# Softmax of a local attention: the subtraction of the row maximum moved from VectorE into the exponentials of ScalarE

**Profiler page.** One profiled execution on the slowest core, in us unless ns is written; L12 is line 12 of the kernel. 1 busy time (PEld: TensorE's weight loads), 2 busy tenths in 40 slices (PEclk: granted clock), 3 DMA queues, 4 the chain that ended last, 5 costly groups with the idle time before them and its releaser, 6 DMA issues. The chain is left out here.

```text
span 778.6 us, 20220 instructions; the slowest of 8 cores (773.3 to 778.6 us)
## 1 busy us (share of the span) xinstructions
PE 627.8 (81%) x7800; PEld 399.6 (51%) x7800; DVE 604.0 (78%) x1302; ACT 442.7 (57%) x853; POOL 430.5 (55%) x515
## 2 busy tenths in 40 slices
PE   9207679899989998999899899977466878795994
PEld 6106246465656565655556465645233445563563
DVE  4997578989989989898889899965778666653445
ACT  2020367768767868787777768763255645572220
POOL 2000888788877887988688788831354151500000
PEclk8757679999999999999999999997569989898898
DMA  4810000000600141043105100010050000000000
GB/s 109 216 42 0 0 26 26 26 26 26 166 26 26 49 141 50 2 110 92 38 24 146 47 27 26 27 45 5 16 165 1 2 1 1 2 2 1 1 0 15
DMA packets 34401, 34.01 MB, mean 44 GB/s; under 512 B 6657, under 2 KB 26882, under 8 KB 34306
## 3 DMA queue, kind: packets, MB, share of 16 engines
q1 hardware_dynamic: 33584, 32.37, 15.2%
q10 hardware_dynamic: 722, 0.35, 0.3%
HBM read 21.44 MB, written 0.26 MB: 28 GB/s over the span
## 5 line engine op out<-in xcount | busy, mean ns | idle before, releaser
L818 POOL TENSOR_TENSOR stack_rn<-stack_ss,all_neg_half 128x8 f32<-128x8 f32 x96 | 161.4, 1685 | 24.0 <-DVE stack_ss L1060 23.9
L824 POOL TENSOR_TENSOR stack_t<-stack_qc,stack_sinq 128x256 f32<-128x256 f32 x192 | 138.3, 742 | 39.0 <-ACT stack_qc L862 31.8
L928 PE MATMUL stack_q_ps<-early_wqk,stack_XT 128*128 128x512 f32 x192 | 103.2, 632 | 5.8 <-DVE stack_qk L1079 5.8
L875 ACT COPY early_QK<-stack_tr_ps 128x512 f32<-128x512 f32 x96 | 56.9, 593 | 31.0 <-PE stack_tr_ps L940 30.7
L1060 DVE TENSOR_REDUCE stack_ss<-stack_sq 128x8 f32<-128x512 f32 x96 | 65.1, 678 | 7.5 <-ACT stack_sq L858 7.4
L858 ACT ACTIVATE stack_sq<-stack_q_ps 128x512 f32<-128x512 f32 x96 | 57.0, 609 | 21.7 <-PE stack_q_ps L928 21.7
L940 PEld LDWEIGHTS stack_tr_ps<-all_first_ident,stack_qk 128*128 128x128 f32 x384 | 45.6, 144 | 44.4 <-DVE stack_qk L1079 22.2
L940 PE MATMUL stack_tr_ps<-all_first_ident,stack_qk 128*128 128x128 f32 x384 | 62.0, 285 | 7.4 <-ACT early_QK L875 3.7
L888 ACT COPY early_PT<-stack_s_ps 64x512 f32<-64x512 f32 x96 | 55.9, 582 | 10.6 <-PE stack_s_ps L964 8.0
L829 POOL TENSOR_TENSOR stack_t<-stack_t 128x512 f32<-128x512 f32 x48 | 61.0, 1270 | 0.0
L862 ACT COPY stack_qc<-stack_q_ps 128x512 f32<-128x512 f32 x96 | 57.0, 594 | 6.2 <-PE stack_q_ps L928 4.5
(11 more groups left out here) (327 smaller groups left out, 1514.8 us busy)
## 6 DMA issues: line engine op xcount, KB each, us to landing
stack_V<-stack_V SPq DMA_DIRECT2D x24, 384.0 KB, 3.5
early_wqk<-in_wqkv SPq DMA_DIRECT2D x12, 512.0 KB, 6.6
early_wv<-in_wqkv SPq DMA_DIRECT2D x6, 512.0 KB, 9.3
early_wo<-in_wo SPq DMA_DIRECT2D x6, 512.0 KB, 11.1
early_w<-in_w SPq DMA_DIRECT2D x6, 341.0 KB, 9.6
stack_V<-stack_V SPq DMA_DIRECT2D x24, 64.0 KB, 3.2
early_w<-in_w SPq DMA_DIRECT2D x6, 192.0 KB, 7.9
late_moe_w_g<-in_moe_w_g SPq DMA_DIRECT2D x1, 1024.0 KB, 10.6
```

Source lines behind the costliest of these rows:

```text
L818: pool.tensor_tensor(rn[:, n, :], ss[:, n, :], neg_half[:, 0:8], ALU.pow).then_inc(rn_made.sem, 1)
L824: last = pool.tensor_tensor(o, x, s, ALU.mult)
L875: copy(QK[:, :, 2 * g:2 * g + 2, W + t * P:W + (t + 1) * P], tr_ps[:].rearrange("p (z c) x -> p z c x", z=2)) \
L928: mm(bank(i, step, n)[:], hT(n % 2), wqk[:, p, n // 2].rearrange("p c n -> p (c n)"), start=True, stop=True) \
```

**Timings so far.**

- time, median of 3 runs: 787.3 us (781.48 to 826.82)
- the profiled execution: its own time: 780.54 us
- the profiled execution: span of its slowest core: 778.6 us
- TensorE matmul busy: 627.8 us (81%)
- VectorE busy: 604.0 us (78%)
- ScalarE busy: 442.7 us (57%)
- GpSimd busy: 430.5 us (55%)
- line L1096, once per turn, 12 times: first and last start: 135.4 and 538.1 us
- ACT_TABLE_LOAD at L879 and at L901 (exponential, GELU), 12 each: 1283 ns each

**Computes.**

```python
for i in range(DEPTH):                       # DEPTH = 6
    x = attn_layer(shift_tokens(x), ...) + x
    x = ffn_layer(shift_tokens(x), ...) + x

# inside attn_layer: 16 heads of 64, windows of 32 queries, each sees 64 keys
sim = jnp.einsum('bhwie,bhwje->bhwij', bq, bk2) * QK_SCALE
sim = jnp.where(mask, -jnp.finfo(sim.dtype).max, sim)
attn = jax.nn.softmax(sim, -1)
out = jnp.einsum('bhwij,bhwje->bhwie', attn, bv2)
```

**Patch.** VectorE's step "shift" becomes "top": it makes the negated maximum and no longer subtracts. ScalarE's step "exp" makes eight activations of 64 columns, each with its column of `top` as bias, in place of one of 512 columns. VectorE's step now waits for the exponentials of the turn before, since `top` is read by them. The times in AT, and with them the order of the steps of all engines, are new; the first two score tiles of a turn now stand several microseconds earlier.

```diff
-        PERIOD = 34.473
+        PERIOD = 33.959
         AT = {
...
-            "v": (26.915, 33.613, 39.058, 42.051),
-            "vkeep": (29.301, 34.669, 40.929, 43.107),
-            "scores": (25.295, 40.651),
-            "shift": (27.968, 32.585, 42.153, 43.483),
-            "exp": (32.755, 34.029, 43.597, 45.027),
-            "sum": (34.745, 36.3, 44.813, 46.368),
-            "pT": (36.633, 38.023, 46.536, 48.156),
-            "pTkeep": (37.469, 38.719, 47.437, 48.792),
-            "move": (35.312, 43.75),
-            "pv": (44.731, 47.076, 50.064, 51.044),
+            "v": (23.624, 29.809, 30.669, 39.049),
+            "vkeep": (27.781, 31.651, 37.551, 40.696),
+            "scores": (21.434, 37.299),
+            "top": (23.292, 24.532, 39.132, 40.322),
+            "exp": (24.31, 30.811, 39.856, 41.176),
+            "sum": (25.737, 31.801, 41.527, 43.082),
+            "pT": (27.543, 33.519, 43.249, 44.805),
+            "pTkeep": (32.621, 34.361, 44.065, 45.441),
+            "move": (32.294, 41.339),
+            "pv": (36.219, 40.009, 46.713, 47.693),
...
                 elif step == "exp":
-                    act.wait_ge(*p_shifted(i, n + 1))
-                    nc.scalar.activation(s_ps[n % 2][:], s_ps[n % 2][:], ACT.Exp).then_inc(p_exp.sem, 1)
+                    act.wait_ge(*top_made(i, n + 1))
+                    for g in range(8):
+                        group = s_ps[n % 2][:, g * 2 * W:(g + 1) * 2 * W]
+                        last = nc.scalar.activation(group, group, ACT.Exp, bias=top[:, n, g:g + 1])
+                    last.then_inc(p_exp.sem, 1)
...
-                elif step == "shift":
+                elif step == "top":
                     dve.wait_ge(*s_made(i, n // HALVES + 1))
-                    red(top[:, n, :], keys(s_ps[n % 2][:]), op=ALU.max, axis=X_AXIS).then_inc(top_made.sem, 1)
-                    dve.wait_ge(*top_made(i, n + 1))
-                    tt(keys(s_ps[n % 2][:]), keys(s_ps[n % 2][:]), bc(top[:, n, :], 2, 2 * W), ALU.subtract).then_inc(p_shifted.sem, 1)
+                    dve.wait_ge(*p_exp(i - 1, n + 1))
+                    red(top[:, n, :], keys(s_ps[n % 2][:]), op=ALU.max, axis=X_AXIS, negate=True).then_inc(top_made.sem, 1)
```

More of the change, by code:

```diff
@@ L689, in layer_stack @@
         (proj_made, sq_made, qc_made, ss_made, rn_made, t1_made, t2_made, added, pool_added, scaled, flip_made, qkT_kept,
-         v_made, v_kept, v_moved0, v_moved1, s_made, p_shifted, p_exp, p_scaled, pT_made, pT_kept,
+         v_made, v_kept, v_moved0, v_moved1, s_made, p_exp, p_scaled, pT_made, pT_kept,
          o_made, oT_kept, y_made, x_added, xf_made, var_made, rstd_made, xn_made, xnT_made, xnT_kept,
@@ L694, in layer_stack @@
             t2_made=CHUNKS, added=CHUNKS - len(POOL_ADDS), pool_added=len(POOL_ADDS), scaled=CHUNKS, flip_made=CHUNKS, qkT_kept=CHUNKS,
-            v_made=4, v_kept=4, v_moved0=16 * 2, v_moved1=16 * 2, s_made=OCTS, p_shifted=SPLITS, p_exp=SPLITS,
+            v_made=4, v_kept=4, v_moved0=16 * 2, v_moved1=16 * 2, s_made=OCTS, p_exp=SPLITS,
             p_scaled=SPLITS, pT_made=SPLITS, pT_kept=SPLITS, o_made=PARTS, oT_kept=PARTS, y_made=1, x_added=1,
@@ new lines, in layer_stack @@
+            "proj": (0, 0.86, 7.13, 8.43, 11.286, 15.254, 20.254, 24.925),
+            "square": (2.122, 3.102, 8.186, 14.182, 15.652, 16.78, 21.78, 28.261),
+            "copy": (1.652, 4.072, 8.676, 9.636, 13.222, 16.31, 21.31, 27.311),
+            "ss": (2.779, 3.976, 11.268, 15.444, 16.914, 20.25, 22.7, 30.416),
+            "root": (3.7, 6.69, 12.3, 16.848, 18.458, 21.448, 26.358, 31.172),
+            "cos": (3.371, 6.963, 11.86, 14.839, 16.309, 17.506, 25.132, 31.008),
+            "sin": (2.32, 5.31, 9.54, 10.92, 13.91, 20.068, 24.978, 27.979),
@@ new lines, in layer_stack @@
+            "add": (4.568, 8.3, 12.584, 15.608, 19.178, 23.738, 27.851, 32.782),
+            "scale": (5.773, 10.678, 14.04, 18.588, 20.842, 28.456, 29.046, 34.186),
+            "flip": (7.99, 12.146, 14.814, 19.814, 23.184, 29.219, 33.079, 35.679),
+            "keep": (9.146, 13.692, 17.27, 20.45, 23.82, 32.131, 33.871, 36.571),
+            "v": (23.624, 29.809, 30.669, 39.049),
+            "vkeep": (27.781, 31.651, 37.551, 40.696),
+            "scores": (21.434, 37.299),
+            "top": (23.292, 24.532, 39.132, 40.322),
@@ new lines, in layer_stack @@
+            "exp": (24.31, 30.811, 39.856, 41.176),
[4 more added lines that the diff above has]
+            "pv": (36.219, 40.009, 46.713, 47.693),
+            "okeep": (38.501, 46.691, 48.631, 49.121),
+            "out": (50.173,),
+            "xadd": (53.879,),
+            "xflip": (55.073,),
+            "stats": (55.559,),
+            "rstd": (57.017,),
@@ L742, in layer_stack @@
+            "xn": (57.851,),
+            "xnflip": (58.664,),
+            "xnT": (59.14,),
+            "up": (59.782, 60.642, 61.978),
+            "gelu": (60.89, 62.71, 63.09),
+            "hh": (61.42, 63.595, 63.985),
+            "down": (65.588,),
+            "xdone": (67.315,),
+            "tables": (-0.273,)}
         AT["weights"] = (max(AT["move"]) + 0.1,)
```

**Effect.** Change in run time: +3.4%.

The kernel takes 810.8 us after the change (810.81 to 812.61 in 4 runs). The ratio to the kernel before is 1.034, with a 95% interval of 1.027 to 1.041: slower by 3.4%. (Two of the four runs of before, 826.82 and 799.58 us, fell in a slower state of the chip and are left out of the ratio, which sets means of 811.3 and 784.4 us side by side.) The profiled execution has a span of 810.6 us on its slowest core, against 778.6 us before. The granted clock of that core is 0.912 over the span, against 0.902, so TensorE's clock doesn't explain the loss.

The account below looks back on a forecast made before the run. TensorE was taken to set the stack's pace, about 35.0 of 36.6 us per turn, VectorE close behind. A gain of 6 to 8 us, from 780 to 787 us before, gave 777 us, range 763 to 792 us.

Parts of the forecast that it names:

- the small exponentials would cost about 0.2 us each, 1.6 us per tile: ScalarE's softmax step: 64 columns with a bias alone estimated at 0.2 us, eight at 1.6 us, replacing one of 0.59 us.
- The forecast of 4 us more per turn: ScalarE's softmax steps: eight small exponentials add 1.0 us per step, 4 us per turn.
- ScalarE, at 32.6 us per turn, would stay under TensorE's 35.0 us: Stack, per turn of 36.6 us: ScalarE rises from 28.6 to about 32.6 us, still under TensorE's about 35.0 us.
- VectorE's 2.8 us per turn would shorten TensorE's waits in part: Stack: dropping four subtractions of 0.70 us takes 2.8 us per turn off VectorE, partly shortening the transposes' waits.
- the new order would give about 6 us: Order of steps in the stack: laid out for a period shorter by 0.51 us, 6 us in 12 turns.
- The strongest way to the other side: Small exponentials at 0.46 us: eight cost 3.7 us, ScalarE needs 41 us per turn, kernel about 835 us; no own chance.
- The chain of maximum, subtraction and exponential growing by 0.3 us: Softmax in the stack: the chain maximum, subtraction, exponential was to grow from 2.0 to 2.3 us.

**Why the prediction was wrong.**

It forecast 777 us (763 to 792) and a small gain; the kernel took 810.8 us.

The main cause of the loss is ScalarE's queue in the stretch of the softmax. Eight exponentials of 64 columns hold ScalarE 1.58 us per score tile where one of 512 columns held it 0.52 us, four times a turn, 12 turns. With the eight made one again (with one bias for all, so that the maximum of seven of the eight groups is left out), and all else of the change kept, the kernel took 783.0 us in place of 810.8. It is the time that ScalarE is held, and not the later probabilities: with one wide exponential in the old order, and six small ones behind it on a spare tile that no other engine waits for, the probabilities were ready earlier than with the eight, ScalarE was held longer (2.02 us), and the kernel took 838.4 us.

- **That the small exponentials would cost about 0.2 us each, 1.6 us per tile.** Right: they start 0.20 us apart. It was an estimate, from copies of 256 columns without and with two operands per partition, and no line of the kernel before showed one of 64 columns. The forecast of 4 us more per turn was right as well: 4 x 1.06 = 4.2 us. The Trainium skill ("ScalarE: Activation LUTs", section "What ACT_TABLE_LOAD costs") gives an ACTIVATE with a bias per partition about 280 ns + 0.833 ns per column, and an overlap of 93 ns with the next one; an estimate from that page is 0.24 us per small exponential. The six on the spare tile, which read and wrote SBUF, were 0.24 us apart and agree; the eight in PSUM were 0.20 us apart, and there the measurement decides.
- **That ScalarE, at 32.6 us per turn, would stay under TensorE's 35.0 us, so that its new work would be free.** This is the step that failed. The sums were right (ScalarE's 28.6 us in 34.5, scaled to the new turn of 39.2 us, is 32.5 us); comparing them over a whole turn was the error. ScalarE's busy time isn't spread evenly: over 34.5 us of the kernel before it was busy 78%, but in the 8.54 us from the third exponential of a turn to the last copy of the attention's output 97%, with TensorE at 100% and VectorE at 96%. With the new softmax put into the old order (817.9 us) that same stretch took 10.63 us: 2.09 us longer, for 2.12 us more on ScalarE. The slack lay elsewhere in the turn, and each engine runs its steps in one fixed order, so it can't use it for this. Per turn 2.7 us of the 4.24 came through in the old order (36.6 to 39.3 us).
- **That VectorE's 2.8 us per turn would shorten TensorE's waits in part.** Wrong in the old order: with the subtraction gone and one exponential with a bias the kernel took 784.7 us, a ratio of 0.999 to before. VectorE's busy time fell from 604.0 to 575.4 us and the span didn't fall. The bias held ScalarE 0.07 us longer per tile, 3.4 us in all, so a gain of a few us on VectorE's side may be hidden in it. In the new order the subtraction matters: with one wide exponential the kernel took 807.3 us with it and 783.0 us without it. ScalarE idled 37.6 us for it, since the order puts the exponential right behind the maximum. That is a cost of the order when it is used for the old softmax, and no gain over the kernel before.
- **That the new order would give about 6 us.** It was smaller than that, and each pair of runs points the same way: with the eight exponentials in both, the new order has a ratio of 1.034 / 1.040 = 0.995 to the old, about 4 us, though the intervals of the two (1.027 to 1.041 and 1.037 to 1.042) overlap; with one exponential 0.996 / 0.999 = 0.997, about 2 us, with intervals that just overlap; with six small exponentials beside the one, 1.067 / 1.072 = 0.996. The times in the table that orders the steps say where steps stand. They aren't a forecast: by them a turn lasts 34.5 us, by the trace 36.6 us.
- **The strongest way to the other side: small exponentials of 0.46 us, and 835 us.** The side was right, the condition wrong: it wanted ScalarE's sum per turn to pass the length of a turn before anything was lost. The loss came at 0.20 us each, with that sum far below the turn.
- **The chain of maximum, subtraction and exponential growing by 0.3 us.** It grew from 1.98 us (0.69 + 0.70 + 0.59) to 2.4 us (0.69 + 1.73), and that wasn't what cost. In the run with the six on a spare tile the probabilities were ready 0.67 us after the exponential's start and not 1.73 us, and the kernel took 838.4 us, against 817.9 us with the eight in the same order.

The Trainium skill ("Perfetto Trace Analysis", section "Optimizing Scalar/DVE Operations") advises to group work into larger operations where the engine is saturated. The trace agrees once "saturated" is asked of the stretch and not of the kernel: at 97% in 8.54 us, splitting one instruction of 512 columns into eight cost 4.1%.

How the first two exponentials of a turn share in the loss was read from the trace alone (0.6 and 1.4 us in two neighbouring turns); no run changed them by themselves.

**What to carry to other kernels.**

Before work is moved to an engine that looks idle, read that engine's busy share in the very stretch where the work will stand, from the first new instruction to the next hand-over. An engine at 57% of the kernel can be at 97% there, and then nearly all that is added is paid (here 2.09 us of 2.12). Count the instructions that a move makes: exponentials with a bias cost nothing here as one wide instruction and 4% as eight. The wide one has one bias per row for all 512 columns, though, and in these runs that was the maximum of one group of the eight. They show what the instruction costs; whether such a softmax would be accurate enough for use they don't show. And to judge a new order of steps, run it with the work that it was laid out for; crossed with other work it can show a loss that has nothing to do with the change.

**What the runs showed of the hardware that was not expected.**

- A bias per partition made the exponential of 512 columns 0.665 to 0.674 us long where it was 0.583 to 0.591 us without: 0.08 us.
- Small exponentials of 64 columns start 0.20 us apart when they read and write PSUM, and 0.24 us apart when they read and write SBUF.
- Instructions behind a row of small ones show longer durations and yet start at the same pace: 0.74, 0.74 and 0.76 us at starts 0.46 to 0.48 us apart (322.61, 323.09, 323.55 us), where the same ones last 0.60 us otherwise. The mean of the copies of the projections rose from 594 to 629 ns in the kernel after that way. Durations of ScalarE overlap; the distance between starts is what an instruction costs.
